# Turning a channel's factors by token with DVE block transposes and SyncE moves in place of TensorE transposes

## The chip, the core and the metric

One core of a Trainium2 chip runs the whole program. The metric is device time in microseconds (us) of one execution, the median of several runs. The engines are TensorE (PE in the rows; PEld is its weight load, which overlaps it), VectorE (DVE), ScalarE (ACT), GpSimd (POOL) and SyncE (SP, here the queue that issues DMA transfers; SPq in the rows).

## What is computed

The reference is an attention layer, a routed feed-forward layer ("f1"), a message layer, and the routed feed-forward layer again ("f2"), on 4 batches of 1024 tokens with 128 features. The change lies in the message layer alone, of which this is the core (z is the layer-normed input, 16 channels of rank 64):

```python
qz_u = z @ U.T * SCALE ; qz_v = z @ V.T * SCALE      # per batch: [16 channels, 1024 tokens, 64]
message_F = einsum('bcsr,bctr->bcst', qz_u, qz_v)    # [1024, 1024] per batch and channel
qh = sigmoid(message_F)
qh_v1 = einsum('bcst,bctr->bcsr', qh, qz_v)
qh_v2 = einsum('bcst,bcsr->bctr', qh, qz_u)
message_G = (qh_v1 @ U + qh_v2 @ V) * SCALE          # x = x + message_G
```

## The kernel before

`message_phase` goes through 64 channels (4 batches of 16); n is the channel's number and p = n % 2 names the buffer it uses. Batches 0 and 1 run channels 2 to 13 in a hardware loop of two channels a turn; the other channels are written out. Every engine has its own list of steps for a channel, in the order in which `body` writes them, and the engines meet only at semaphores: there is no scheduler, an engine that waits holds back everything behind it in its own list.

For one channel the steps are:

- **Factors.** TensorE (`factors`, L2262 to L2264) makes u and v of the channel as a tile of 128 rows (64 ranks of u, 64 of v) by 1024 tokens in PSUM (`unit`). ScalarE (`empty_factors`, L2448, L2449) copies it to `uv32` and to `own_hi`, its leading part; GpSimd (`low_factors`, L2562) forms the rest, `own_lo`.
- **Swapped factors.** The product u times v needs both halves on the same partitions, so a copy with u and v exchanged is kept in `swap_hi` and `swap_lo`. ScalarE writes `swap_hi` (`swap_high`, L2459 and L2460); SyncE moves `swap_lo` by two DMA transfers (`swap`, L2203 and L2204).
- **Factors by token.** The two later products need u and v with tokens on the partitions. TensorE turns `uv32` with 16 small transposes into `unit` (`by_token`, L2297 and L2299), and ScalarE copies the result to `tok[p]` (`empty_tokens`, L2454).
- **Forces and sigmoids.** Four rounds j of `forces` (L2317, 12 matmuls each) fill `f_ps`, ScalarE takes the sigmoid of each into `sig` (L2470, 2 a round).
- **Onto targets.** For each round, 8 matmuls with `tok` as weights and `sig` as the moving tile (L2330).
- **Turned sigmoids.** DVE transposes `sig` in 32 by 32 blocks into `turned[g]` (`turn`, L2696, 2 a round; g is 0 for rounds 0 and 1, and 1 for rounds 2 and 3). A transpose across the whole tile also needs the blocks moved between groups of 32 partitions: SyncE issues 16 DMA transfers for each g (`shuffle`, L2209), each from 32 partitions to 32 others, 4 KB a partition, into `sigT[g]`.
- **Onto sources.** For each g, 32 matmuls with `tok` as weights and `sigT[g]` as the moving tile (L2342). They run one channel later: `onto_sources(n - 1, 0)` and `onto_sources(n - 1, 1)` stand in channel n's list on TensorE.
- **Message.** ScalarE and DVE split the results (L2477, L2482, L2700, L2705), TensorE multiplies them with the channel's output weights (L2359), which GpSimd splits (L2571 to L2576) from `uv` and from `swapped_uv`, a copy of all 16 channels' weights with the halves exchanged that two DMA transfers make once at the start (L2197).

TensorE's list for channel n is: forces 0, onto targets 3 of n - 1, onto sources (n - 1, 0), forces 1, onto targets 0, factors of n + 1, forces 2, onto targets 1, onto sources (n - 1, 1), by token of n + 1, forces 3, onto targets 2, message of n - 1.

SyncE's list for channel n is: wait for DVE's turns of rounds 0 and 1, 8 moves of `shuffle(n, 0)`, the 2 moves of `swap(n + 1)`, 8 more moves of `shuffle(n, 0)`, wait for the turns of rounds 2 and 3, 16 moves of `shuffle(n, 1)`: 34 transfers a channel.

`turned[g]` and `sigT[g]` exist once each, so DVE's turn of round 0 (or 2) of channel n waits until the shuffle of the same g of channel n - 1 has landed.

Of the kernel before, what the change touches and what calls it, by code (L numbers as in the profile page):

```python
# [14 lines left out]
P = 128  # L15
# [3 lines left out]
HALF = 512  # L19
# [2021 lines left out]
def message_phase(nc, k):  # L2041

    PAIRS = TILES // 2
    SIDE = TILES // 2
    MOVES = 16
    CHANNELS = BATCH * CH
    LATE = ALL // HALVES
# [10 lines left out]
    with ExitStack() as ctx, ExitStack() as phase:  # L2058
# [12 lines left out]
        mean, spread, work, dev, rstd = (sb(n, [P, ALL]) for n in ("mean", "spread", "work", "dev", "rstd"))  # L2071
        swapped_uv = sb("swapped_uv", [P, CH * DIM])
        z = sb("z", [P, TILES, DIM])
# [5 lines left out]
        (own_hi, own_lo), (swap_hi, swap_lo) = ([[t[:, a, :] for t in both] for a in range(2)] for both in (own, swapped_uv_st))  # L2079
        tok = [sb(f"tok{i}", [P, 2, TILES, RANK]) for i in range(2)]  # L2080
        sig = [[sb(f"sig{i}{s}", [P, SEQ]) for s in range(2)] for i in range(2)]
# [14 lines left out]
        def route_tile(i):  # L2096
# [23 lines left out]
            sem(n) for n in ("link", "var_ready", "dev_ready", "z_ready", "z_full", "zT_high", "zT_ready"))  # L2120
        w_high, w_ready, uv_full, uv_taken, lo_ready, tok_full, tok_taken = (
            sem(n) for n in ("w_high", "w_ready", "uv_full", "uv_taken", "lo_ready", "tok_full", "tok_taken"))
        f_full, sig_ready, p2_done, turn_ready, p1_done = (
# [16 lines left out]
        sems.extend(k["sent", "f1"])  # L2140
        swapped = [sem(f"swapped{i}") for i in range(2)]
        high_swapped = sem("high_swapped")
        shuffled = [sem(f"shuffled{g}") for g in range(2)]
# [50 lines left out]
        @block.sync  # L2194
        def _(sp):
            for to, of in ((slice(0, RANK), slice(RANK, P)), (slice(RANK, P), slice(0, RANK))):
                sp.dma_start(swapped_uv[to, :], k["uv"][of, :]).then_inc(factors_swapped, 16)  # L2197

            def swap(m, p):

                sp.wait_ge(lo_ready, m + 1)
                dst, src = swap_lo[p], own_lo[p]
                sp.dma_start(dst[0:RANK, :].bitcast(F32), src[RANK:P, :].bitcast(F32)).then_inc(swapped[p], 16)  # L2203
                sp.dma_start(dst[RANK:P, HALF:SEQ].bitcast(F32), src[0:RANK, HALF:SEQ].bitcast(F32)).then_inc(swapped[p], 16)  # L2204
# [12 lines left out]

            swap(0, 0)
            for i, s in enumerate(scattered):
                sp.wait_ge(s, scattered_by(NB, i))  # L2220
            for g in range(2):
                bring_back(g)

            def body(b, c, n, p):
                if b == 0 and at(c, CH - 2):
                    sp.wait_ge(token_done, 2 * GTOK)
                    for g in range(2, GROUPS_LATE):
                        bring_back(g)
                sp.wait_ge(turn_ready, 8 * n + 4)
                shuffle(n, 0, range(2))  # L2230
                if not final(n):
                    swap(n + 1, 1 - p)
                shuffle(n, 0, range(2, 4))
                sp.wait_ge(turn_ready, 8 * n + 8)
                shuffle(n, 1, range(4))
            channels(sp, body)

        @block.tensor
        def _(pe):
# [48 lines left out]

            def by_token(m):

                pe.wait_ge(uv_taken, 2 * m + 2)
                for t in range(TILES):
                    for a in range(2):
                        rows = slice(a * RANK, (a + 1) * RANK)
                        to, part = unit[a][:, t * RANK:(t + 1) * RANK], tile_of(uv32[rows, :], t)
                        if t:
                            mm = pe.transpose(to, part, k["ident"][rows, rows])  # L2297
                        else:
                            mm = pe.matmul(to, part, k["ident"][rows, rows], start=True, stop=True)  # L2299
                        if t == TILES - 1:  # L2300
                            mm.then_inc(tok_full, 1)

            def forces(n, j, p):

                if j == 0:
                    pe.wait_ge(swapped[p], 16 * (n - p) + 32)
                    pe.wait_ge(high_swapped, n + 1)
                if not (first(n) and j == 0):
# [11 lines left out]
            def onto_targets(n, j, p):  # L2320

                if j == 0:
                    pe.wait_ge(tok_taken, 2 * n + 2)
                    if not first(n):
# [3 lines left out]
                for s in range(2):  # L2328
                    for h in range(2):
                        mm = pe.matmul(v2_ps[h * RANK:(h + 1) * RANK, :], tok[p][:, 0, j + s * SIDE, :],  # L2330
                                       sig[j % 2][s][:, h * HALF:(h + 1) * HALF], start=(j == 0 and s == 0), stop=(j == PAIRS - 1 and s == 1))
                mm.then_inc(p2_done, 1)

            def onto_sources(n, g, p):
# [5 lines left out]
                for jj in range(TILES):  # L2340
                    for h in range(2):
                        mm = pe.matmul(v1_ps[h * RANK:(h + 1) * RANK, g * 2 * P:(g + 1) * 2 * P], tok[p][:, 1, jj, :],  # L2342
                                       sigT[g][:, :, 2 * h:2 * h + 2, jj, :].rearrange("p i s a -> p s i a"), start=(jj == 0), stop=(jj == TILES - 1))
# [31 lines left out]
            factors(0, 0, 0, 0)  # L2375
            by_token(0)

            def body(b, c, n, p):
# [27 lines left out]
                if at(c, 1) and b:  # L2406
                    turn_message(b - 1)

                    pe.wait_ge(x_added, 2 * b)
                if not final(n):  # L2410
                    by_token(n + 1)
                forces(n, 3, p)
                onto_targets(n, 2, p)
                if not first(n):
                    if final(n):
                        message(n - 1, msg_added, 2 * (n - 2) + 1)
                    else:
                        message(n - 1, tok_taken, 2 * (n + 1) + 1)
                if at(c, CH - 2) and b + 1 < BATCH:
# [9 lines left out]
        def _(act):  # L2429
# [10 lines left out]
            def empty_factors(m, p):  # L2440

                if not first(m):

                    act.wait_ge(lo_ready, m)
                for i in range(2):
                    cols = slice(i * HALF, (i + 1) * HALF)
# [3 lines left out]

            def empty_tokens(m, p):
                for i in range(2):
                    act.wait_ge(tok_full, 2 * m + i + 1)
                    act.copy(tok[p][:, i, :, :].rearrange("p t r -> p (t r)"), unit[i][:, :]).then_inc(tok_taken, 1)  # L2454

            def swap_high(m, p):
# [58 lines left out]
            empty_factors(0, 0)  # L2515
            empty_tokens(0, 0)
            swap_high(0, 0)

            def body(b, c, n, p):
# [4 lines left out]
                if not first(n):  # L2524
                    high_targets(n - 1)
                    high_sources(n - 1, 0)
                if routed_at(b, c, SCALED_AT + 1):
                    act.wait_ge(half_var, 1)
# [14 lines left out]
                if not final(n):  # L2543
                    swap_high(n + 1, 1 - p)
                if not first(n):
                    high_sources(n - 1, 1)
                if not final(n):
                    empty_tokens(n + 1, 1 - p)
                sigmoids(n, 3)
                if at(c, CH - 2) and b + 1 < BATCH:  # L2550
# [7 lines left out]
        def _(pool):  # L2558
# [4 lines left out]

            def message_weights(n, c):
                if not first(n):

                    pool.wait_ge(fin_full, 2 * n)
                sides = [k["uv"][:, ds(c * DIM, DIM)], swapped_uv[:, ds(c * DIM, DIM)]]
                pool.tensor_tensor(passed[:, 0:1], k["ones"][:, 0:1], k["ones"][:, 0:1], ALU.add)  # L2569
# [38 lines left out]
            low_factors(0, 0)  # L2608
            pool.wait_ge(factors_swapped, 32)

# [16 lines left out]
        def _(dve):  # L2627
# [61 lines left out]
            def turn(n, j, s):  # L2689
# [163 lines left out]
            for m in range(2):  # L2853
                weights(m, m, m)
            low_z(0)

            def body(b, c, n, p):
# [24 lines left out]
                for s in range(2):  # L2882
                    turn(n, 2, s)
                if not first(n):
                    empty_sources(n - 1, 1)
# [119 lines left out]
```

## Time and profile before

| | us |
|---|---|
| median of 3 runs | 2883.33 (2882.63 to 2888.2) |
| the profiled execution | 2883.23 |
| its span, first to last instruction | 2881.5 |
| message layer: first matmul of L2317 to last start of L2359 | 1014.9 to 2614.7 |
| start of one channel's forces to the next one's | 24.35 in most channels |

The profiled execution's time is 1.73 us longer than its span and 0.1 us shorter than the median. A row of the timeline merges neighbouring instructions of one line: its start, the time from its start to the end of its last instruction, and xN for their number; what stands in brackets is the idle time of the engine before it and what ended that. On SyncE a row's instruction is the issue of a transfer, from the moment its waits are met until the queue can take the next; the transfer itself goes on after that.

### The profile page before, as it was taken

The page shows a single profiled execution, that of the slowest core. Times are in us where ns is not written, and L with a number is a line of the kernel's source. Part 1 is how long each engine was busy: PE and PEld are TensorE (multiplying, and loading weights), DVE is VectorE, ACT ScalarE, POOL GpSimd, SP SyncE. Part 2 cuts the span into 40 slices and gives each one's busy share as a digit, 9 for nine tenths or more (in the row PEclk, how much of TensorE's full clock was granted, in tenths as well). Part 3 has the DMA queues.
Part 4 walks back from the last instruction along what each step waited for, and adds up shares of the span by engine and source line. Part 5 has one row for each costly group of instructions (what it writes and reads, how often), then busy time and mean ns, then how long its engine had stood idle before and what let it go on. Part 6 is the DMA issues. An engine that isn't in the chain of part 4 may idle for free. (4 is left out here: it accounts for less than half of the span.)

```text
span 2881.5 us, 53224 instructions
## 1 busy us (share of the span) xinstructions
PE 2680.9 (93%) x18766; PEld 1684.9 (58%) x18766; DVE 1754.7 (61%) x3423; ACT 1602.5 (56%) x2674; POOL 805.3 (28%) x1176
## 2 busy tenths in 40 slices
PE   5899998998599889999999999999999999994997
PEld 3555565665488745555555555555555555553886
DVE  7677777774666655555655555555556655554666
ACT  2666666666644455555555556565565555554443
POOL 4142422322475311111111111122122122320742
PEclk8999999999699989999999999999999999997998
DMA  6500000001344268888878887777777788885222
GB/s 104 84 16 16 8 16 16 16 16 46 100 125 141 74 164 192 188 188 198 189 185 188 188 188 183 185 183 175 186 185 182 182 198 201 197 192 191 76 78 87
DMA packets 196858, 383.94 MB, mean 133 GB/s; under 512 B 45377, under 2 KB 109002, under 8 KB 195242
## 3 DMA queue, kind: packets, MB, share of 16 engines
q1 hardware_dynamic: 188010, 363.33, 52.9%
q0 software_dynamic: 8640, 17.84, 1.9%
q8 instruction: 130, 2.13, 0.3%
q14 instruction: 78, 0.64, 0.1%
HBM read 38.10 MB, written 39.86 MB: 27 GB/s over the span
## 5 line engine op out<-in xcount | busy, mean ns | idle before, releaser
L2696 DVE STREAM_TRANSPOSE m_turned<-m_sig 128x1024 f32<-128x1024 f32 x512 | 613.8, 1228 | 480.8 <-ACT m_sig L2470 470.5
L2470 ACT ACTIVATE m_sig<-m_f_ps 128x1024 f32<-128x1024 f32 x512 | 496.6, 1022 | 284.7 <-PE m_f_ps L2317 284.4
L2330 PE MATMUL m_v_ps<-m_sig,m_tok 128*64 128x512 f32 x2048 | 496.6, 606 | 0.0
L2342 PE MATMUL m_v_ps<-m_sigT,m_tok 128*64 128x256 f32 x4096 | 467.2, 381 | 8.0 <-DMA m_sigT<-m_turned 7.9
L1027 DVE TENSOR_REDUCE a_maxima<-a_bank 128x1 f32<-128x512 f32 (+4 forms) x624 | 366.9, 643 | 123.4 <-PE a_bank L624 73.5
L788 ACT ACTIVATE a_prob<-a_bank 128x512 f32<-128x512 f32 (+1 forms) x608 | 321.6, 584 | 191.6 <-PE a_bank L636 188.1
L2317 PE MATMUL m_f_ps<-m_swap,m_own 64*128 64x512 f32 x1536 | 417.5, 404 | 8.0 <-DMA m_swap<-m_own 4.6
L2317 PE MATMUL m_f_ps<-m_own,m_swap 64*128 64x512 f32 x1536 | 417.7, 404 | 0.0
L2342 PEld LDWEIGHTS m_v_ps<-m_sigT,m_tok 128*64 128x64 f32 x4096 | 293.7, 138 | 207.4 <-issue 63.4
L2562 POOL TENSOR_TENSOR m_own<-m_uv,m_own 128x1024 fp32r<-128x1024 f32 x64 | 152.1, 2377 | 732.1 <-ACT m_own L2449 732.1
L2317 PEld LDWEIGHTS m_f_ps<-m_swap,m_own 64*128 64x128 f32 x1536 | 270.5, 186 | 102.2 <-issue 46.9
L636 PE MATMUL a_bank<-a_qmT,k_apart 128*128 128x512 f32 (+3 forms) x768 | 262.9, 404 | 18.0 <-DVE a_maxima L1027 9.3
L2317 PEld LDWEIGHTS m_f_ps<-m_own,m_swap 64*128 64x128 f32 x1536 | 270.3, 186 | 6.0
L621 PE MATMUL a_bank<-k_apart,a_qT 128*128 128x512 f32 (+3 forms) x768 | 246.2, 381 | 24.2 <-DVE a_maxima L1027 9.8
L2330 PEld LDWEIGHTS m_v_ps<-m_sig,m_tok 128*64 128x64 f32 x2048 | 124.3, 136 | 238.9 <-issue 238.9
L2482 ACT CAST m_v1T_hi<-m_v_ps 128x256 fp32r<-128x256 f32 x128 | 47.7, 373 | 305.7 <-PE m_v_ps L2342 302.3
L2705 DVE TENSOR_TENSOR m_v1T_lo<-m_v_ps,m_v1T_hi 128x256 fp32r<-128x256 f32 x128 | 54.3, 424 | 241.0 <-ACT m_v1T_hi L2482 241.0
L1680 POOL DMA_INDIRECT back_rows<-f_y_rows,f_goes_to x142 | 138.7, 977 | 161.0 <-DVE f_y_rows L1963 147.1
L636 PEld LDWEIGHTS a_bank<-a_qmT,k_apart 128*128 128x128 f32 x768 | 130.5, 196 | 90.2 <-issue 64.3
L621 PEld LDWEIGHTS a_bank<-k_apart,a_qT 128*128 128x128 f32 x768 | 146.0, 201 | 56.9 <-DVE a_maxima L1027 21.8
L2569 POOL TENSOR_TENSOR m_passed<-ones 128x1 f32<-128x1 f32 x64 | 12.3, 192 | 525.5 <-PE m_unit L2359 525.5
L1500 PE MATMUL f_y_ps<-f_w_down,f_innerT 128*128 x1136 | 150.3, 275 | 1.4 <-DVE f_y_rows L1963 1.1
(454 smaller groups left out, 4247.2 us busy)
## 6 DMA issues: line engine op xcount, KB each, us to landing
m_sigT<-m_turned SPq DMA_DIRECT2D x2048, 128.0 KB, 2.3
m_swap<-m_own SPq DMA_DIRECT2D x64, 256.0 KB, 3.3
f_t_rows<-f_sent_rows SPq DMA_DIRECT2D x142, 65.0 KB, 1.9
f_sent_rows<-clear_rows SPq DMA_DIRECT2D x34, 260.0 KB, 9.4
k_apart<-a_kT SPq DMA_DIRECT2D x64, 128.0 KB, 2.4
m_swap<-m_own SPq DMA_DIRECT2D x64, 128.0 KB, 3.1
f_h<-back_rows SPq DMA_DIRECT2D x8, 512.0 KB, 5.6
rows<-back_rows SPq DMA_DIRECT2D x6, 512.0 KB, 4.3
```

What stands on the lines that cost most here:

```text
L621: mm = pe.matmul(out[:, i, :], qT[g % 2][:, qt * P:(qt + 1) * P], k_apart[g % 2][:, h + i, k0:k1], start=(i == 0 or not masked), stop=not ...
L636: mm = pe.matmul(out[:, i, :], k_apart[g % 2][:, h + i, j * P:(j + 1) * P], qmT[g % 2][:, q0:q1], start=True, stop=True)
L788: act.activation(prob[j % 2][:, h:h + heads, prob_cols(j, q0, q1)], src, ACT.Exp).then_inc(u.free(), 1)
L1027: dve.tensor_reduce(maxima[:, qt, h:h + heads, part], src, AX.X, ALU.max).then_inc(u.free(), 1)
L1500: mm = pe.matmul(y_ps[:, 0:DIM], innerT[p][:, ib * P:(ib + 1) * P], w_down[:, ds(e * INTER + ib * DIM, DIM)], start=(ib == 0), stop=(ib == ...
L1680: pool.indirect_dma_start(back_rows[:, :], bass.IndirectOffsetOnAxis(ap=goes_to[n % GOES][:, :], axis=0), y_rows[n % RESULTS][:, :], None) ...
L2317: mm = pe.matmul(f_ps[s][:, cols], tile_of(u[rows, :], j + s * SIDE), v[rows, cols], start=start, stop=stop)
L2330: mm = pe.matmul(v2_ps[h * RANK:(h + 1) * RANK, :], tok[p][:, 0, j + s * SIDE, :], sig[j % 2][s][:, h * HALF:(h + 1) * HALF], start=(j == ...
L2342: mm = pe.matmul(v1_ps[h * RANK:(h + 1) * RANK, g * 2 * P:(g + 1) * 2 * P], tok[p][:, 1, jj, :], sigT[g][:, :, 2 * h:2 * h + 2, jj, :].rea ...
L2470: act.activation(sig[j % 2][s][:, :], f_ps[s][:, :], ACT.Sigmoid).then_inc(sig_ready, 1)
L2562: pool.tensor_tensor(own_lo[p][:, :], uv32[:, :], own_hi[p][:, :].bitcast(F32), ALU.subtract).then_inc(lo_ready, 1)
L2696: dve.transpose(turned[g][:, :, q, :, :], sig[j % 2][s][:, :].rearrange("p (t j a) -> p j t a", j=4, a=STACK)).then_inc(turn_ready, 1)
```

## The change

- `by_token` leaves TensorE and `empty_tokens` leaves ScalarE. DVE turns `uv32` in 32 by 32 blocks into `turned_uv` (`turn_factors`, one instruction of the shape of L2696, between the turns of round 2 and the split of `onto_sources(n - 1, 1)`). Of the 16 blocks of 32 partitions by 256 elements, SyncE moves the 12 off the diagonal into `tok` (`by_token`, 1 KB a partition), and ScalarE copies the 4 on the diagonal (`keep_tokens`, behind the sigmoids of round 3).
- The layout of `tok` changes: the 64 columns that a matmul loads as weights lay next to each other, and now lie 8 elements (32 bytes) apart (`by_rank`).
- ScalarE also writes `swap_lo`, by two copies behind those of `swap_hi` (`swap_factors`); SyncE's two transfers for it go.
- `swapped_uv` holds one channel. ScalarE writes it by two copies of 64 by 128 in every channel (`swap_weights`), GpSimd's `message_weights` waits for that, and the two transfers at the start go.
- The 16 moves of `shuffle(n, 0)` stand together, and the 12 moves of `by_token(n + 1)` behind them, ahead of `shuffle(n, 1)`. They wait for `turn_factors(n + 1)` and for `onto_sources(n - 1, 1)`, which reads the `tok` buffer that they overwrite.

```diff
             def shuffle(n, g, groups):
...
+            def by_token(m, p):
+
+                sp.wait_ge(uv_turned, m + 1)
+                if not (isinstance(m, int) and m < 2):
+
+                    sp.wait_ge(p1_done, 2 * m - 2)
+                for i in range(4):
+                    for j in (j for j in range(4) if j != i):
+                        sp.dma_start(tok[p][j * STACK:(j + 1) * STACK, i, :, :],
+                                     turned_uv[i * STACK:(i + 1) * STACK, j, :, :]).then_inc(tok_moved, 16)
...
                 sp.wait_ge(turn_ready, 8 * n + 4)
-                shuffle(n, 0, range(2))
+                shuffle(n, 0, range(4))
                 if not final(n):
-                    swap(n + 1, 1 - p)
-                shuffle(n, 0, range(2, 4))
+                    by_token(n + 1, 1 - p)
                 sp.wait_ge(turn_ready, 8 * n + 8)
                 shuffle(n, 1, range(4))
...
+            def by_rank(tile, i, t):
+                return tile[:, 2 * i:2 * i + 2, :, t].rearrange("p q a -> p (q a)")
...
-                    pe.wait_ge(tok_taken, 2 * n + 2)
+                    pe.wait_ge(tok_moved, TOKEN_MOVES * n + TOKEN_MOVES)
+                    pe.wait_ge(tok_kept, n + 1)
...
-                        mm = pe.matmul(v2_ps[h * RANK:(h + 1) * RANK, :], tok[p][:, 0, j + s * SIDE, :],
+                        mm = pe.matmul(v2_ps[h * RANK:(h + 1) * RANK, :], by_rank(tok[p], 0, j + s * SIDE),
...
-                if not final(n):
-                    by_token(n + 1)
                 forces(n, 3, p)
...
+            def swap_factors(m, p):
 
                 act.wait_ge(uv_taken, 2 * m + 2)
                 act.copy(swap_hi[p][0:RANK, :], uv32[RANK:P, :])
-                act.copy(swap_hi[p][RANK:P, HALF:SEQ], uv32[0:RANK, HALF:SEQ]).then_inc(high_swapped, 1)
+                act.copy(swap_hi[p][RANK:P, HALF:SEQ], uv32[0:RANK, HALF:SEQ])
+                act.wait_ge(lo_ready, m + 1)
+                act.copy(swap_lo[p][0:RANK, :], own_lo[p][RANK:P, :].bitcast(F32))
+                act.copy(swap_lo[p][RANK:P, HALF:SEQ], own_lo[p][0:RANK, HALF:SEQ].bitcast(F32)).then_inc(swapped, 1)
...
+            def turn_factors(m):
+
+                dve.wait_ge(uv_taken, 2 * m + 2)
+                if not first(m):
+
+                    dve.wait_ge(tok_moved, TOKEN_MOVES * m)
+                    dve.wait_ge(tok_kept, m)
+                dve.transpose(turned_uv[:, :, :, :].rearrange("p j a t -> p j t a"), uv32[:, :].rearrange("p (t j a) -> p j t a", j=4, a=STACK)).then_inc(uv_turned, 1)
```

SyncE, the first of the two channels of the hardware loop, before (32x1024 is 32 partitions by 1024 elements; x8 is eight issues in a row):

```order
L2165 ISA
L2209 DMA m_sigT<-m_turned 32x1024 x8
L2201 REGISTER_ALU
L2203 DMA m_swap<-m_own 64x1024
L2204 DMA m_swap<-m_own 64x512
L2209 DMA m_sigT<-m_turned 32x1024 x8
L2234 REGISTER_ALU
L2209 DMA m_sigT<-m_turned 32x1024 x16
```

The same channel on SyncE with the change:

```order
L2166 ISA
L2200 DMA m_sigT<-m_turned 32x1024 x16
L2205 REGISTER_ALU
L2208 ISA
L2211 DMA m_tok<-m_turned_uv 32x256 x12
L2235 REGISTER_ALU
L2200 DMA m_sigT<-m_turned 32x1024 x16
```

Two moves of 64 partitions have gone, and 12 of 32 partitions by 256 elements stand behind the first 16 of the shuffle: 44 issues in place of 34.

ScalarE, from the sigmoids of round 2 to those of round 3 in the same channel, before:

```order
L2470 ACTIVATE m_sig<-m_f_ps 128x1024 x2
L2459 CAST m_swap<-m_uv 64x1024
L2460 CAST m_swap<-m_uv 64x512
L2480 REGISTER_ALU
L2482 CAST m_v1T_hi<-m_v_ps 128x256
L2454 COPY m_tok<-m_unit 128x512 x2
L2464 REGISTER_ALU
```

The same piece of ScalarE with the change, up to the copies behind the sigmoids of round 3:

```order
L2450 CAST m_swap<-m_uv 64x1024
L2451 CAST m_swap<-m_uv 64x512
L2452 REGISTER_ALU
L2453 CAST m_swap<-m_own 64x1024
L2454 CAST m_swap<-m_own 64x512
L2482 REGISTER_ALU
L2484 CAST m_v1T_hi<-m_v_ps 128x256
L2466 REGISTER_ALU
L2470 REGISTER_ALU
L2472 ACTIVATE m_sig<-m_f_ps 128x1024 x2
L2444 COPY m_tok<-m_turned_uv 32x256 x4
```

The two copies of `tok` ahead of the sigmoids have gone, two copies of `swap_lo` stand in front of L2484, and four short copies of `tok` behind the sigmoids.

## Rows read from the trace of the kernel before

**Rows 1.** Stretches: one channel, then SyncE's whole run of shuffles; columns in row one.

```profile
core 0: us, PE busy (x) PEld busy (x) DVE busy (x) ACT busy (x) POOL busy (x), PEclk, DMA share, GB/s
1177.82:1202.17 24.35, 24.35 (x188) 13.56 (x184) 12.68 (x16) 13.77 (x19) 4.42 (x7) 1.00 0.80 188
...
1026.30:2604.40 1578.10, 1564.88 (x11518) 870.82 (x11516) 864.37 (x1175) 901.71 (x1256) 325.03 (x491) 1.00 0.80 189
```

**Rows 2.** Timeline of SyncE, about one channel.

```profile
1176.61 23.04 SPq L2209 DMA_DIRECT2D m_sigT<-m_turned  x32
1199.77 0.53 SPq L2203 DMA_DIRECT2D m_swap<-m_own  x1
1200.34 0.60 SPq L2204 DMA_DIRECT2D m_swap<-m_own  x1
...
1183.58 9.51 SPq L2209 DMA_DIRECT2D m_sigT<-m_turned  x15
...
1194.69 4.97 SPq L2209 DMA_DIRECT2D m_sigT<-m_turned  x8
```

**Rows 3.** Waits of SyncE in one channel (1176.8 to 1201.2): total us, times, longest.

```profile
SPq L2209 <- DVE m_turned L2696: 2.8, 2, 1.5
```

**Rows 4.** Waits of SyncE in the whole run of shuffles: total us, times, longest.

```profile
SPq L2209 <- DVE m_turned L2696: 151.6, 110, 12.5
```

**Rows 5.** Issues by line, whole trace: ns min/median/max; second row: L2209's us to landing.

```profile
L2209 SPq DMA_DIRECT2D m_sigT<-m_turned x2048: 507/592/2130, 1026.3 to 2603.8; - x187
...
DMA to landing us min/median/max: 2.2/2.3/3.9
...
L2203 SPq DMA_DIRECT2D m_swap<-m_own x64: 461/591/2002, 1011.3 to 2563.9; - x64
...
L2204 SPq DMA_DIRECT2D m_swap<-m_own x64: 590/600/1407, 1011.8 to 2564.5; - x64
```

**Rows 6.** Timeline of SyncE at the program's start: issues that read from HBM.

```profile
2.38 0.25 SPq L187 DMA_DIRECT2D vec_row<-in_L_attn_a_kln_b_dram  x1
...
3.38 0.43 SPq L191 DMA_DIRECT2D w_qkv<-in_L_attn_a_Wk_dram  x1
3.85 0.43 SPq L191 DMA_DIRECT2D w_qkv<-in_L_attn_a_Wv_dram  x1
```

**Rows 7.** Timeline of TensorE around the transposes by token.

```profile
1197.93 3.62 PE L2342 MATMUL m_v_ps<-m_sigT,m_tok 128*64 128x256 f32 x32
1201.48 0.44 PE L2299 MATMUL m_unit<-ident,m_uv 64*128 64x64 f32 x4
1201.75 0.60 PE L2297 MATMUL m_unit<-ident,m_uv 64*128 64x64 f32 x14
1202.17 0.47 PE L2317 MATMUL m_f_ps<-m_own,m_swap 64*128 64x512 f32 x1
```

**Rows 8.** Timeline of DVE there: round 2's turns and what follows.

```profile
1197.40 2.37 DVE L2696 STREAM_TRANSPOSE m_turned<-m_sig 128x1024 f32<-128x1024 f32 x2 [2.31 <-ACT m_sig L2470]
1202.00 0.43 DVE L2705 TENSOR_TENSOR m_v1T_lo<-m_v_ps,m_v1T_hi 128x256 fp32r<-128x256 f32 x1 [2.23 <-ACT m_v1T_hi L2482]
```

**Rows 9.** Timeline of TensorE at the layer's end: a group of L2342 behind a wait.

```profile
2606.23 6.25 PE L2342 MATMUL m_v_ps<-m_sigT,m_tok 128*64 128x256 f32 x32 [6.53 <-DMA m_sigT<-m_turned]
```

**Rows 10.** Weight loads of L2342 in one channel: busy us, mean ns, idle before.

```profile
L2342 PEld LDWEIGHTS m_v_ps<-m_sigT,m_tok 128*64 128x64 f32 x64 | 4.6, 137 | 3.2 <-issue 1.1
```

**Rows 11.** Timeline of ScalarE in the same channel.

```profile
1184.46 1.94 ACT L2470 ACTIVATE m_sig<-m_f_ps 128x1024 f32<-128x1024 f32 x2 [2.95 <-PE m_f_ps L2317]
...
1198.31 1.04 ACT L2459 CAST m_swap<-m_uv 64x1024 fp32r<-64x1024 f32 x1
1199.37 0.62 ACT L2460 CAST m_swap<-m_uv 64x512 fp32r<-64x512 f32 x1
1201.60 0.37 ACT L2482 CAST m_v1T_hi<-m_v_ps 128x256 fp32r<-128x256 f32 x1 [1.61 <-PE m_v_ps L2342]
```

**Rows 12.** Timeline of GpSimd there: the low part of the factors.

```profile
1196.12 2.37 POOL L2562 TENSOR_TENSOR m_own<-m_uv,m_own 128x1024 fp32r<-128x1024 f32 x1 [10.96 <-ACT m_own L2449]
```

More of the change, by code:

```diff
@@ L2079, in message_phase @@
         (own_hi, own_lo), (swap_hi, swap_lo) = ([[t[:, a, :] for t in both] for a in range(2)] for both in (own, swapped_uv_st))
-        tok = [sb(f"tok{i}", [P, 2, TILES, RANK]) for i in range(2)]
+        turned_uv = sb("turned_uv", [P, 4, STACK, TILES])
+        tok = [sb(f"tok{i}", [P, 4, STACK, TILES]) for i in range(2)]
         sig = [[sb(f"sig{i}{s}", [P, SEQ]) for s in range(2)] for i in range(2)]
@@ L2140, in message_phase @@
         sems.extend(k["sent", "f1"])
-        swapped = [sem(f"swapped{i}") for i in range(2)]
-        high_swapped = sem("high_swapped")
+        swapped, tok_moved = sem("swapped"), sem("tok_moved")
         shuffled = [sem(f"shuffled{g}") for g in range(2)]
@@ L2195, in _ @@
         def _(sp):
[L2196 to L2204, printed above, removed]
             def shuffle(n, g, groups):
@@ L2287, in count @@
                 pe.matmul(unit[1][:, ROUTE:2 * ROUTE], k["ones"][:, :], flat, start=True, stop=True).then_inc(counts_full, 1)
[L2289 to L2301, printed above, removed]
+            def by_rank(tile, i, t):
+                return tile[:, 2 * i:2 * i + 2, :, t].rearrange("p q a -> p (q a)")
             def forces(n, j, p):
                 if j == 0:
-                    pe.wait_ge(swapped[p], 16 * (n - p) + 32)
-                    pe.wait_ge(high_swapped, n + 1)
+                    pe.wait_ge(swapped, n + 1)
                 if not (first(n) and j == 0):
@@ L2341, in onto_sources @@
                     for h in range(2):
-                        mm = pe.matmul(v1_ps[h * RANK:(h + 1) * RANK, g * 2 * P:(g + 1) * 2 * P], tok[p][:, 1, jj, :],
+                        mm = pe.matmul(v1_ps[h * RANK:(h + 1) * RANK, g * 2 * P:(g + 1) * 2 * P], by_rank(tok[p], 1, jj),
                                        sigT[g][:, :, 2 * h:2 * h + 2, jj, :].rearrange("p i s a -> p s i a"), start=(jj == 0), stop=(jj == TILES - 1))
@@ L2417, in body @@
                     else:
-                        message(n - 1, tok_taken, 2 * (n + 1) + 1)
+                        message(n - 1, uv_taken, 2 * (n + 1) + 1)
                 if at(c, CH - 2) and b + 1 < BATCH:
@@ L2449, in empty_factors, with keep_tokens, swap_weights @@
                     act.copy(own_hi[p][:, cols], unit[i][:, :]).then_inc(uv_taken, 1)
[L2451 to L2456, printed above, removed]
+            def keep_tokens(m, p):
+                act.wait_ge(uv_turned, m + 1)
+                for i in range(4):
+                    rows = slice(i * STACK, (i + 1) * STACK)
+                    ins = act.copy(tok[p][rows, i, :, :], turned_uv[rows, i, :, :])
+                ins.then_inc(tok_kept, 1)
+            def swap_factors(m, p):
                 act.wait_ge(uv_taken, 2 * m + 2)
                 act.copy(swap_hi[p][0:RANK, :], uv32[RANK:P, :])
-                act.copy(swap_hi[p][RANK:P, HALF:SEQ], uv32[0:RANK, HALF:SEQ]).then_inc(high_swapped, 1)
+                act.copy(swap_hi[p][RANK:P, HALF:SEQ], uv32[0:RANK, HALF:SEQ])
+                act.wait_ge(lo_ready, m + 1)
+                act.copy(swap_lo[p][0:RANK, :], own_lo[p][RANK:P, :].bitcast(F32))
+                act.copy(swap_lo[p][RANK:P, HALF:SEQ], own_lo[p][0:RANK, HALF:SEQ].bitcast(F32)).then_inc(swapped, 1)
+            def swap_weights(n, c):
+                if not first(n):
+                    act.wait_ge(fin_w_ready, n)
+                act.copy(swapped_uv[0:RANK, :], k["uv"][RANK:P, ds(c * DIM, DIM)])
+                act.copy(swapped_uv[RANK:P, :], k["uv"][0:RANK, ds(c * DIM, DIM)]).then_inc(factors_swapped, 1)
             def sigmoids(n, j):
@@ L2515, in _ @@
             empty_factors(0, 0)
[L2516 to L2517 removed]
+            swap_factors(0, 0)
+            keep_tokens(0, 0)
             def body(b, c, n, p):
@@ L2543, in body @@
                 if not final(n):
-                    swap_high(n + 1, 1 - p)
+                    swap_factors(n + 1, 1 - p)
                 if not first(n):
                     high_sources(n - 1, 1)
+                sigmoids(n, 3)
                 if not final(n):
-                    empty_tokens(n + 1, 1 - p)
-                sigmoids(n, 3)
+                    keep_tokens(n + 1, 1 - p)
                 if at(c, CH - 2) and b + 1 < BATCH:
@@ L2855, in _ @@
             low_z(0)
+            turn_factors(0)
             def body(b, c, n, p):
@@ L2883, in body @@
                     turn(n, 2, s)
+                if not final(n):
+                    turn_factors(n + 1)
                 if not first(n):
```

16 lines of the change are left out of this document (9 added, 7 removed).

## The prediction, made before the change was run

> **What bounds the kernel now.** First the stretches, because only the message layer changes. In one channel TensorE is busy for all of its 24.35 us at the full granted clock (1.00), DVE for 12.68, ScalarE for 13.77 and GpSimd for 4.42; over the 1578 us in which shuffles are issued TensorE is busy for 1565 [rows 1]. So today the layer runs at TensorE's pace. But that table leaves out SyncE, which counts as busy nowhere; its own timeline has to be read beside it. There the shuffle's issues follow each other almost without a gap for 23 us of a channel, then come the two transfers of `swap_lo`, then the next shuffle [rows 2]. The waits of SyncE show how much room it has: 2.8 us of a 24.35 us channel [rows 3], 151.6 us of the whole run [rows 4]. SyncE is the second bound, 2.8 us behind TensorE, and the change takes work from the first and gives work to the second.
>
> **The price of one issue.** Fifteen shuffle moves in a row last 9.51 us, and the last of them is busy for 0.592 [rows 2, 5]: (9.51 - 0.59) / 14 = 0.637 us from one issue to the next. Check: 34 issues at 0.637 are 21.7 us, and 24.35 - 2.8 = 21.55. It doesn't go by the bytes: a shuffle move (32 partitions of 4 KB, 128 KB) has a median of 592 ns, L2203 (64 partitions, 256 KB) 591, L2204 (64 partitions, 128 KB) 600 [rows 5]. An issue that ends a wait is shorter, 507 ns, L2209's least [rows 5].
>
> **The change on SyncE.** A channel loses 2 issues and gains 12: 44 in place of 34. The new moves are 32 partitions of 1 KB, SBUF to SBUF like the rows above, and since double the bytes and double the partitions change nothing there, I price them at 0.637 too. Then a channel needs 44 x 0.637 = 28.0 us of SyncE, against 24.35 now. The other end of this price is taken from the cheapest issues in the trace: those that read many rows from HBM follow each other at 3.85 - 3.38 = 0.47 us, and one that moves a single row is busy for 0.25 us [rows 6], some 0.29 with a gap of 0.04 as between the shuffle's issues. I take 0.637, because source, target and partitions are those of L2209, and keep 0.47 for the range.
>
> For the whole layer: shuffles are issued from 1026.3 to 2604.4, 1578.1 us [rows 1, 5]. Waits are 151.6 of it [rows 4], so 1426.5 us go to 2048 + 2 x 63 + 2 = 2176 issues (the last two bring rows back from the layer before): 0.656 each. The 0.019 above 0.637 are single issues of up to 2.1 us [rows 5], some 41 us in all, which I leave as they are. The change adds 10 x 63 = 630 issues, 401 us, and fills the waits, -151.6. The 110 issues that ended those waits lose their shorter form, 110 x 0.085 = 9 us. Sum: 401 - 152 + 9 = **+258 us**. If the long issues grow with the number of issues, 630 x 0.019 = 12 us come on top.
>
> **Whether SyncE then ever waits.** The shuffle waits for turns whose chain (forces, sigmoids, DVE) is as long as before; today SyncE comes on average 1.4 us too early (2.8 us, 2 waits) [rows 3], and with ten more issues it comes later. So those waits go, and what is late next is TensorE, waiting for the shuffle and for `tok`. The new wait, of the token moves, holds back 12 moves and the 16 of the next shuffle behind them, so it has to be weighed. It asks for DVE's `turn_factors` and for `onto_sources(n - 1, 1)`. Even at today's pace DVE ends round 2's turns at 1199.77, one more turn of 1.2 us ends at 1201.0, and TensorE's group ends at about 1201.5 [rows 7, 8]. SyncE comes there behind 16 issues that begin at 1194.69 [rows 2], at 1194.7 + 10.2 = 1204.9. It costs nothing.
>
> **TensorE.** The 16 transposes go: from 1201.48 to the next forces at 1202.17 [rows 7], 0.69 us a channel, so TensorE needs 23.66. This gain is worth nothing while SyncE needs 28.0; TensorE gets 4.3 us of idle time a channel. If it stands still for long, its clock falls: behind a wait of 6.53 us at the layer's end a group of L2342 takes 6.25 us [rows 9] in place of 3.62 [rows 7]. Paid once in each channel that is 2.63 us, 26.3 in all, still under 28.0.
>
> `tok` is now loaded as weights with its elements 32 bytes apart, which no row shows. Today the 64 loads of L2342 cover 4.6 us of a channel, 72 ns each, beside matmuls that follow each other at 3.62 / 32 = 113 ns [rows 7, 10]. At twice the time a load would take 144 ns and the group would be load-bound, 64 x 0.031 = 2.0 us a channel: hidden under the 4.3. From below it is zero. At the other end, loads of 137 ns [rows 10] that overlap nothing, 64 x 0.137 = 8.8 us, would make TensorE the bound again. I take the hidden case, since loads overlap matmuls throughout today. The Trainium skill (Advanced Engine Details and Errata, Memory Cachelines) says that an SBUF access which goes to another 16-byte line each time pays a penalty, and 32 bytes is such a step; it speaks against this layout, and no run here shows its size.
>
> **ScalarE, DVE, GpSimd.** ScalarE gains two copies of `swap_lo` like those of `swap_hi`, 1.04 + 0.62 us, and six short copies, none above the 0.37 of L2482: at most 3.9 us on 13.77 [rows 1, 11], and the token copies go. GpSimd's low part is there at 1196.12 + 2.37 = 1198.49 [rows 12], before ScalarE ends its high copies at 1199.99, so the added wait is over when it comes; the two copies end at 1201.65, beside L2482 at 1201.60 [rows 11]. The four copies of `tok` stand ahead of 2.95 us of idle time [rows 11]. DVE's added turn falls into 2.23 us of idle time [rows 8]; were its strided writing to take double, 2.4 us, it would still lie inside the 28. GpSimd's new wait is for a copy made a channel earlier. All at nothing; their cover is the layer's own pace.
>
> **The rivals.**
> *A. Issues are no bound (faster).* If a move of 1 KB rows issues in under (23.66 - 32 x 0.637) / 12 = 0.27 us, TensorE stays the bound and its 0.69 us count: 63 x 0.69 = 43 us, 2840. For it: a single-row issue is busy for 0.25 us [rows 6]. Against it: no issue with many rows comes near that, and three shapes of SBUF moves cost the same [rows 5]. The Trainium skill (DMA: Bandwidth & Descriptors, Issuing engines are not separate DMA queues) says that the time to start a transfer is usually small beside the transfer; by that only bytes would count, 12 x 32 = 384 KB against 256 + 128 now, and the time would be this rival's. The trace disagrees as far as sums go: 0.59 us is small beside the 2.3 us of a landing, but one queue issues them one behind the other.
> *B. A cheaper issue, still bound.* At the HBM rows' 0.47 us [rows 6] a channel needs 20.4 + 5.6 = 26.0: 12 x 0.167 x 63 = 126 us less than my sum, 3015. At 0.29 it is 23.9, the point where nothing measurable happens.
> *C. The strided weights bound TensorE.* From 4.3 us a channel on they decide. At three times 72 ns, 64 x 0.103 = 6.6 us, a channel takes 30.3 us: 63 x 5.9 = 372 us more than now, 3255.
>
> **How the numbers follow.** The profiled execution is 2883.2 us, 0.1 below the median of the runs shown, so nothing is to be shifted: 2883.2 + 258 = 3141, and 3153 with more long issues. SyncE's queue as bound at about 0.637: 0.78. B, between 2890 and 3100: 0.09. C: 0.05. A: 0.06. A price near 0.29, within 0.2%, which is about what a measurement of this kernel can tell from no change: 0.02. So slower 0.92, same 0.02, faster 0.06. The range goes from B's bound, 3015, to 3190, which leaves 35 us above for long issues and a little of C.
>
> **What would show it.** In the changed profile SyncE's issues should stand without a wait through the layer, 44 to a channel and 28 us from one channel's forces to the next; the token moves' median should be about 590 ns; TensorE should wait for the shuffle's landing in front of L2342's second group, with some 3 to 4 us of idle time a channel; the weight loads of `tok` show C directly. It is wrong if the token moves issue in 0.3 us or less, if the waits of SyncE don't vanish, or if TensorE is still busy for the whole channel.

## The result, and the profile after

| us | before | after |
|---|---|---|
| median of 8 runs each | 2883.48 | 3154.99 (3148.73 to 3160.37) |
| ratio after to before | | 1.0938 (interval 1.0926 to 1.095) |
| the profiled execution | 2883.23 | 3151.47 |
| SyncE's run of shuffles, first issue to end of the last | 1578.1 | 1846.3 |

The profiled executions differ by 268.2 us, and so do the two runs of shuffles: all of the loss lies between the first and the last shuffle. The ratios of this document leave out one execution of the kernel before, which took 3427.23 us at a granted clock of 0.741, where the others of its session had 0.965 or more.

The stretches, which answer to [rows 1] (one channel, then the whole run of shuffles; the columns are those of row one):

```profile
core 0: us, PE busy (x) PEld busy (x) DVE busy (x) ACT busy (x) POOL busy (x), PEclk, DMA share, GB/s
1228.00:1255.95 27.95, 24.29 (x162) 15.86 (x162) 14.56 (x16) 17.27 (x27) 4.42 (x7) 1.00 0.71 163
1026.00:2872.30 1846.30, 1636.62 (x10378) 1022.80 (x10374) 985.57 (x1238) 1070.95 (x1633) 324.28 (x491) 0.95 0.69 161
```

No engine of the table is full any more. TensorE has 3.66 us of idle time in this channel, where it had none, and the DMA engines are less busy than before (0.71 against 0.80). A reader who stops at these columns finds no bound at all. SyncE's timeline has it (start, time to the end of the last, count), beside [rows 2]:

```profile
1209.63 7.47 SPq L2211 DMA_DIRECT2D m_tok<-m_turned_uv  x12
1217.22 20.29 SPq L2200 DMA_DIRECT2D m_sigT<-m_turned  x32
1237.70 7.48 SPq L2211 DMA_DIRECT2D m_tok<-m_turned_uv  x12
1245.29 20.55 SPq L2200 DMA_DIRECT2D m_sigT<-m_turned  x32
```

From one group of token moves to the next it is 28.07 us, with 44 issues back to back; from the second group on, the layer's distances lie between 28.0 and 30.5, 28.9 on average. The waits of SyncE, then of TensorE, over the whole layer (total us, times, longest), beside [rows 4]:

```profile
SPq L2200 <- DVE m_turned L2699: 12.8, 15, 5.8
```

```profile
PE m_v_ps L2332 <- DMA m_sigT<-m_turned: 188.6, 62, 6.6
PE m_v_ps L2320 <- DMA m_tok<-m_turned_uv: 14.3, 16, 2.4
```

The waiting has changed sides. SyncE waited 151.6 us for DVE's turns and now waits 12.8; TensorE now waits once a channel, in front of the second group of "onto sources" (L2332, before L2342), for moves that SyncE issued too late. DVE waits for them too, 376.9 us in 65 times where it had 10.2 in 6, since its next turn writes the `turned` that they read. The issues by line (ns min/median/max), beside [rows 5]:

```profile
L2200 SPq DMA_DIRECT2D m_sigT<-m_turned x2048: 507/591/2262, 1026.0 to 2871.7; - x187
...
L2211 SPq DMA_DIRECT2D m_tok<-m_turned_uv x768: 507/591/1724, 1010.5 to 2838.0; - x192
```

A token move of 32 KB costs SyncE what a shuffle move of 128 KB costs. TensorE's timeline, beside [rows 7], and the weight loads of one channel, beside [rows 10]:

```profile
1200.71 5.31 PE L2332 MATMUL m_v_ps<-m_sigT,m_tok 128*64 128x256 f32 x32 [2.20 <-DMA m_sigT<-m_turned]
...
1214.24 3.62 PE L2332 MATMUL m_v_ps<-m_sigT,m_tok 128*64 128x256 f32 x32
...
1229.14 3.74 PE L2332 MATMUL m_v_ps<-m_sigT,m_tok 128*64 128x256 f32 x32 [2.66 <-DMA m_sigT<-m_turned]
```

```profile
L2332 PEld LDWEIGHTS m_v_ps<-m_sigT,m_tok 128*64 128x64 f32 x64 | 6.5, 197 | 4.2 <-issue 3.9
```

A load with its elements 32 bytes apart takes 197 ns in place of 137, but the group without a wait still takes 3.62 us. Behind a wait it takes 3.74 or 5.31. The last two places are DVE's added turn, beside [rows 8], and ScalarE's new copies, beside [rows 11]:

```profile
1231.43 2.07 DVE L2708 STREAM_TRANSPOSE m_turned_uv<-m_uv 128x1024 f32<-128x1024 f32 x1
```

```profile
1228.31 1.04 ACT L2453 CAST m_swap<-m_own 64x1024 fp32r<-64x1024 f32 x1
1229.37 0.62 ACT L2454 CAST m_swap<-m_own 64x512 fp32r<-64x512 f32 x1
...
1236.41 1.63 ACT L2444 COPY m_tok<-m_turned_uv 32x256 f32<-32x256 f32 x4
```

Both engines stay far from full in the stretch above (14.56 and 17.27 of 27.95).

### The profile page after: what moved, and what is told of

Same layout as the page of the kernel before. It is cut to its first block and busy times, and to the rows that moved or that the text cites. A ratio compares the mean times of both kernels' runs of the same rounds, so it can differ in the third digit from the quotient of the medians.

```text
span 3149.7 us, 52321 instructions
## 1 busy us (share of the span) xinstructions
PE 2756.2 (88%) x17614; PEld 1839.3 (58%) x17614; DVE 1878.7 (60%) x3487; ACT 1775.2 (56%) x3058; POOL 804.6 (26%) x1176
## 5 line engine op out<-in xcount | busy, mean ns | idle before, releaser
L2699 DVE STREAM_TRANSPOSE m_turned<-m_sig 128x1024 f32<-128x1024 f32 x512 | 613.8, 1228 | 673.3 <-DMA m_sigT<-m_turned 376.9
L2332 PE MATMUL m_v_ps<-m_sigT,m_tok 128*64 128x256 f32 x4096 | 554.6, 431 | 188.7 <-DMA m_sigT<-m_turned 188.6
L2332 PEld LDWEIGHTS m_v_ps<-m_sigT,m_tok 128*64 128x64 f32 x4096 | 424.2, 203 | 355.3 <-issue 180.4
L2320 PE MATMUL m_v_ps<-m_sig,m_tok 128*64 128x512 f32 x2048 | 513.8, 623 | 14.7 <-DMA m_tok<-m_turned_uv 14.3
L2565 POOL TENSOR_TENSOR m_own<-m_uv,m_own 128x1024 fp32r<-128x1024 f32 x64 | 151.6, 2368 | 753.3 <-ACT m_own L2437 753.3
L2484 ACT CAST m_v1T_hi<-m_v_ps 128x256 fp32r<-128x256 f32 x128 | 47.7, 372 | 482.4 <-PE m_v_ps L2332 482.4
L2320 PEld LDWEIGHTS m_v_ps<-m_sig,m_tok 128*64 128x64 f32 x2048 | 186.7, 202 | 224.2 <-issue 197.3
```

The source lines that it names most:

```text
L2320: mm = pe.matmul(v2_ps[h * RANK:(h + 1) * RANK, :], by_rank(tok[p], 0, j + s * SIDE), sig[j % 2][s][:, h * HALF:(h + 1) * HALF], start=(j ...
L2565: pool.tensor_tensor(own_lo[p][:, :], uv32[:, :], own_hi[p][:, :].bitcast(F32), ALU.subtract).then_inc(lo_ready, 1)
```

## The experiments

The theory is that SyncE's list of issues sets the pace at some 0.64 us an issue, whatever an issue carries. The rivals are that the moves cost by what they carry, that the strided weights or the new work on ScalarE and DVE hold the channel up, or that the change does harm in some other place of its order. In the expectations the kernels are named by what differs.

**Fewer moves.** `no_moves` issues none of the token moves from channel 2 on and leaves out SyncE's waits for them, `six_moves` issues six of twelve behind the same waits; all the rest of the change stays.

```diff
             def by_token(m, p):
 
+                if not (isinstance(m, int) and m < 2):
+                    return
                 sp.wait_ge(uv_turned, m + 1)
-                if not (isinstance(m, int) and m < 2):
-
-                    sp.wait_ge(p1_done, 2 * m - 2)
```

> The changed kernel, but from channel 2 on the 12 token moves are left out (the off-diagonal blocks of tok keep those of channels 0 and 1, so that part of the message is not computed from the right channel); DVE's turn, ScalarE's copies, the strided weights and all else stay. Issue-queue theory: SyncE has 32 issues a channel, 32 x 0.637 = 20.4 us, TensorE bounds again at 24.35 - 0.69 + about 0.25 (in the changed profile each of the four L2320 groups takes 0.06 us longer) = 23.9: 2883 - 0.45 x 63 = about 2855. Rival (strided weights, or ScalarE's and DVE's longer lists, make the loss): stays above 3050.

> The changed kernel with 6 of the 12 token moves from channel 2 on (the other six blocks of tok are not renewed). Issue-queue theory: 38 issues, 38 x 0.637 = 24.2 us a channel, just above TensorE's 23.9: 3155 - 6 x 62 x 0.637 = about 2918, down to 2880 if long issues fall too. Rival (one step, the wait for the token moves as such costs): near 3150.

Measured: 2865.51 us without (0.9939 of before, 0.992 to 0.9958), 2916.79 with six (1.0116, 1.0091 to 1.0141). The waits of SyncE and a stretch of `no_moves`:

```profile
SPq L2207 <- DVE m_turned L2705: 205.3, 120, 5.7
```

```profile
1200.00:1223.91 23.91, 23.91 (x164) 15.79 (x164) 14.70 (x16) 16.46 (x25) 4.43 (x8) 1.00 0.77 176
```

Without the moves SyncE has its waits back, more than before the change, and TensorE is full again, at 23.91 us a channel. So the strided weights, DVE's turn and ScalarE's copies leave TensorE the bound; what the change loses, it loses by these twelve issues. The last six cost 3154.99 - 2916.79 = 238 us over 62 channels, 3.84 us a channel, 0.640 each; the first six only 51, since they first fill SyncE's slack. `no_moves` came out 10 us above what was expected. Its channel 0 still holds 44 issues on SyncE (the moves for channel 1), and the first two channels, counted from one start of "onto targets" to the next, took 25.19 and 29.47 us where before the change they took 22.24 and 24.34: 8 us of it.

**The same number of moves, with less in them.** From channel 2 on `tiny_moves` moves 32 bytes a partition in place of 1 KB, `one_row_moves` one partition in place of 32; the rest of `tok` is not renewed.

```diff
+                    for i, j in ((i, j) for i in range(4) for j in range(4) if i != j):
+                        sp.dma_start(tok[p][j * STACK:(j + 1) * STACK, i, 0, :],
+                                     turned_uv[i * STACK:(i + 1) * STACK, j, 0, :]).then_inc(tok_moved, 16)
+                    return
...
+                    for i, j in ((i, j) for i in range(4) for j in range(4) if i != j):
+                        sp.dma_start(tok[p][j * STACK:j * STACK + 1, i, :, :],
+                                     turned_uv[i * STACK:i * STACK + 1, j, :, :]).then_inc(tok_moved, 16)
+                    return
```

> The changed kernel with all 12 token moves, but from channel 2 on each carries 32 bytes a partition in place of 1 KB (most of tok is not renewed). Issue-queue theory: the price is the issue's, not the bytes': unchanged, 3150 within 10. Rival (the bytes or the DMA engines bound): toward 2900.

> The changed kernel with all 12 token moves, but from channel 2 on each is one partition of 1 KB in place of 32 (most of tok is not renewed). If the price of an issue comes with its partitions, it is near the 0.25 + 0.04 us of a single-row issue: 20.4 + 12 x 0.29 = 23.9 us a channel, about 2870. If the price is the instruction's alone: 3150.

Measured: 3150.24 us (1.0926, 1.09 to 1.0951) and 3148.85 us (1.0921, 1.0894 to 1.0947). The issues by line, of the first and of the second:

```profile
L2217 SPq DMA_DIRECT2D m_tok<-m_turned_uv x744: 507/591/1937, 1067.1 to 2839.0; - x186
```

```profile
L2217 SPq DMA_DIRECT2D m_tok<-m_turned_uv x744: 497/589/1680, 1064.6 to 2838.5; - x186
```

A thirty-second of the bytes saves nothing, whichever way it is cut. (By the packet counts of the profiles, 223322 and 211418 against 187606 in `no_moves`, a move of one partition is still 32 packets, and a move of 32 partitions 48.) The cheap issues of [rows 6] do not carry over to moves within SBUF.

**The issues alone, in the kernel before.** Ten spare moves of 8 bytes a partition are added to SyncE's list: behind the swap, between the halves of `shuffle(n, 0)` (`before_10_more`), or behind the whole of it (`before_10_behind`, where the change has its own).

```diff
                     swap(n + 1, 1 - p)
+                    if not first(n):
+                        sp.wait_ge(spare_moved, SPARE * n)
+                    for i in range(10):
+                        sp.dma_start(spare[0:STACK, i, :], spare[STACK:2 * STACK, i, :]).then_inc(spare_moved, 16)
                 shuffle(n, 0, range(2, 4))
...
                 shuffle(n, 0, range(2, 4))
+                if not final(n):
+                    if not first(n):
+                        sp.wait_ge(spare_moved, SPARE * n)
+                    for i in range(10):
+                        sp.dma_start(spare[0:STACK, i, :], spare[STACK:2 * STACK, i, :]).then_inc(spare_moved, 16)
                 sp.wait_ge(turn_ready, 8 * n + 8)
```

> The kernel before with 10 more transfers a channel on SyncE, of 32 partitions by 8 bytes between two pieces of a spare tile, behind the two of swap_lo; no other engine waits for them and all else is as before, so the output is whole. Issue-queue theory: 44 issues, 28.0 us a channel as in the changed kernel, about 3145 (3130 to 3160). Rival (the changed kernel's time needs its new waits, its strided weights or its longer lists as well): below 3050.

> As the kernel before with 10 more small transfers a channel on SyncE, but behind the whole of shuffle (n, 0), where the changed kernel has its token moves, and not between its two halves. Theory: between the halves they put off the landing of shuffle (n, 0) by 12 issues, so TensorE's onto sources (n - 1, 0), the forces and the turns behind it come late and SyncE waits some 1.5 us a channel on top of its 28.0 (that run's SyncE waited 109.8 us); behind both halves those waits go and 28.0 us a channel are left: about 3145 (3130 to 3160). Rival (the added transfers themselves cost more than 0.63 us each): near 3240 again.

Measured: 3244.71 us (1.126, 1.124 to 1.1281), 100 above what was expected, and 3153.32 us (1.0934, 1.0914 to 1.0955). The waits of `before_10_more` on SyncE and on TensorE:

```profile
SPq L2212 <- DVE m_turned L2705: 109.8, 58, 12.5
```

```profile
PE m_v_ps L2350 <- DMA m_sigT<-m_turned: 259.9, 65, 7.5
```

The miss shows that the place in the list counts. In `before_10_more` SyncE still waits 109.8 us for turns, so its queue is not full, and yet TensorE waits longer than with the change. The spare moves hold back the second half of `shuffle(n, 0)` and TensorE gets that group late; that this in turn delays the turns for which SyncE asks next is read from the lists. Behind the shuffle these waits of SyncE are nearly gone:

```profile
SPq L2212 <- DVE m_turned L2706: 16.7, 10, 12.5
```

They are 93 us less, and the kernel is 91 us faster. There the same ten moves give the time of the whole change, 3153.32 against 3154.99, in a kernel that still turns its factors on TensorE and swaps by DMA.

**The other parts alone.** `strided_alone` is the kernel before with the 32-byte layout of `tok`; `swaps_only` is the kernel before with `swap_lo` written by ScalarE and the two moves gone from SyncE.

```diff
-        tok = [sb(f"tok{i}", [P, 2, TILES, RANK]) for i in range(2)]
+        tok = [sb(f"tok{i}", [P, 4, STACK, TILES]) for i in range(2)]
...
+                act.copy(swap_lo[p][0:RANK, :], own_lo[p][RANK:P, :].bitcast(F32))
+                act.copy(swap_lo[p][RANK:P, HALF:SEQ], own_lo[p][0:RANK, HALF:SEQ].bitcast(F32)).then_inc(high_swapped, 1)
...
-                sp.dma_start(dst[0:RANK, :].bitcast(F32), src[RANK:P, :].bitcast(F32)).then_inc(swapped[p], 16)
-                sp.dma_start(dst[RANK:P, HALF:SEQ].bitcast(F32), src[0:RANK, HALF:SEQ].bitcast(F32)).then_inc(swapped[p], 16)
```

> The kernel before with the changed layout of tok alone: TensorE's transposes and ScalarE's two copies stay, the copies write 32 bytes apart, the matmuls load 32 bytes apart. If the loads are exposed as the changed kernel's timeline shows (0.06 us behind each of the four L2320 groups, nothing in L2332): 24.35 + 0.25 = 24.6 us a channel, 2883 + 16 = about 2899. If they are hidden altogether: 2883. If ScalarE's strided copies come late on top: over 2910.

> The kernel before with swap_lo written by ScalarE and SyncE's two transfers for it left out; tokens by TensorE as before. SyncE has 32 issues, 20.4 us; TensorE bounds at 24.35 as before: 2883 within 6, if ScalarE's 1.66 us more are hidden. Rival (ScalarE's copies delay its sigmoids and TensorE behind them): over 2895.

Measured: 2899.5 us (1.0064, 1.005 to 1.0078) and 2883.32 us (1.0007, 0.9998 to 1.0016). A stretch of about one channel of `strided_alone`:

```profile
1200.00:1224.60 24.60, 24.60 (x184) 16.54 (x182) 12.64 (x16) 14.71 (x20) 4.44 (x7) 1.00 0.80 187
```

Where TensorE is the bound the layout costs it some 0.25 us a channel (24.58 in most channels against 24.35, and more in some), 63 x 0.25 = 16 us. The copies of `swap_lo` cost nothing that the measurement can tell, and two issues fewer gain nothing while TensorE is full.

**The moves on two queues.** `act_split` does all that the change does, but SyncE issues 4 of the 12 moves, and ScalarE 4 behind its copies of `tok` and 4 behind round 0's sigmoids of the channel that uses them. `act_ten` leaves SyncE 2 and gives ScalarE 5 and 5.

```diff
+    SP_MOVES = [(0, 1), (0, 2), (0, 3), (1, 0)]
+    ACT_EARLY = [(1, 2), (1, 3), (2, 0), (2, 1)]
+    ACT_LATE = [(2, 3), (3, 0), (3, 1), (3, 2)]
...
+            def act_moves(m, p, pairs):
+                for i, j in pairs:
+                    act.dma_start(tok[p][j * STACK:(j + 1) * STACK, i, :, :],
+                                  turned_uv[i * STACK:(i + 1) * STACK, j, :, :]).then_inc(tok_moved, 16)
```

> The changed kernel with 4 of the 12 token moves on SyncE and 8 issued from ScalarE's own queue, 4 behind keep_tokens and 4 behind high_targets in the next channel; nothing left out. SyncE has 36 issues, 22.9 us, ScalarE 17.3 + 8 x 0.6 = 22.1 us, TensorE 23.9 and so the bound: 2883 - 0.44 x 63 = about 2855, faster than both kernels. Rival (issues on ScalarE hold back its sigmoids, or two issuing queues hinder each other): 2890 or more.

> act_split with 2 token moves on SyncE and 10 on ScalarE (5 behind keep_tokens, 5 behind high_targets). act_split's channels are 23.91 us in the hardware loops but 24.5 to 25.6 in many of the written-out ones of the last batch, where SyncE's single long issues leave its 36 issues no room. If that is what keeps act_split at 2866, 34 issues (21.7 us) give back up to 10 us: about 2857. If ScalarE's longer list is next (16.5 us busy, and 10 issues in it): 2866 or more.

Measured: 2865.92 us for `act_split` (0.9944, 0.9931 to 0.9958), 2880.81 us for `act_ten` (0.9995, 0.9986 to 1.0004). `act_split`: one channel, ScalarE's timeline in it, and its issues by line:

```profile
1200.00:1223.91 23.91, 23.91 (x164) 15.77 (x162) 14.69 (x17) 16.46 (x26) 4.43 (x7) 1.00 0.83 194
```

```profile
1205.07 0.59 ACT L2488 CAST m_v2T_hi<-m_v_ps 128x512 fp32r<-128x512 f32 x1
1205.09 2.54 ACTq L2453 DMA_DIRECT2D m_tok<-m_turned_uv  x4
1208.45 0.37 ACT L2493 CAST m_v1T_hi<-m_v_ps 128x256 fp32r<-128x256 f32 x1 [2.79 <-PE m_v_ps L2335]
```

```profile
L2453 ACTq DMA_DIRECT2D m_tok<-m_turned_uv x512: 514/613/1885, 1010.4 to 2557.9; - x171
```

With 36 issues on SyncE the loss is gone: the kernel is 289 us faster than the changed one, and 0.56% faster than the one before. ScalarE pays 613 ns an issue, four of them in a place where it waited 2.79 us for TensorE anyway. A gain of 63 x (24.35 - 23.91) = 28 us would stand there if every channel gained as much as this one; it is some 16 (0.56% of 2881). A part of what is missing lies in the last batch. From 2326 to 2475 us SyncE waits for nothing, and its groups of token moves come (2455.76 - 2331.89) / 5 = 24.8 us apart, against TensorE's 23.91: there 36 issues, single long ones among them, are the bound again. `act_ten` was to give these channels room, 2857 us in all. It has more room on SyncE (waits of 142.1 us, 96 times, against 29.9, 26 times), but is slower. Its row of TensorE's waits, which in `act_split` reads 1.2 us in 3 times:

```profile
PE m_v_ps L2323 <- DMA m_tok<-m_turned_uv: 19.5, 37, 2.0
```

The fifth late issue makes `tok` itself late for "onto targets": 19.5 us of waits in place of 1.2, against 2875.8 - 2865.0 = 10.8 us between the two profiled executions and 14.9 between the medians. In one channel the five late issues end at 1207.08 + 3.09 = 1210.17 us, and "onto targets" starts at 1212.37, when the last has landed. By these figures `act_ten` is limited by how early ScalarE comes to these moves.

**Weights next to each other again.** `close` is the changed kernel, and `act_split_close` is `act_split`, with the 64 columns of a load adjacent; DVE writes `turned_uv` in the same order, and each move then writes 8 pieces of 128 bytes a partition.

```diff
-        tok = [sb(f"tok{i}", [P, 4, STACK, TILES]) for i in range(2)]
+        tok = [sb(f"tok{i}", [P, TILES, 4, STACK]) for i in range(2)]
...
-                        sp.dma_start(tok[p][j * STACK:(j + 1) * STACK, i, :, :],
+                        sp.dma_start(tok[p][j * STACK:(j + 1) * STACK, :, i, :],
```

> The changed kernel with that layout of tok, all 12 moves on SyncE. Issue-queue theory: 44 issues bound, the weights' stride changes nothing, 3150 within 10. If an issue of 256 pieces costs more: above 3170. Rival (strided weights cost something in the changed kernel): about 16 us less, 3135.

> act_split with tok laid out so that the 64 weights of a load lie next to each other: each token move then writes 8 pieces of 128 bytes a partition. Theory: loads fall from 197 to 137 ns, the 0.06 us behind each L2320-type group go, TensorE 23.66 us a channel: act_split's 2866 - 0.25 x 63 = about 2850, if an issue with 256 pieces still costs 0.6 us. Rival (the price of an issue goes with its pieces): 2866 or more.

Measured: 3172.88 us (1.1002, 1.0981 to 1.1023) and 2867.82 us (0.9943, 0.9929 to 0.9957). The first is above the 3170 named for dearer issues; the second is 18 above what was expected, and where its rival had it. The weight loads of `act_split_close`, and the issues of `close`:

```profile
L2335 PEld LDWEIGHTS m_v_ps<-m_sigT,m_tok x4096: 132/137/230, 1037.5 to 2596.9; 128*64 128x64 f32 x196
```

```profile
L2211 SPq DMA_DIRECT2D m_tok<-m_turned_uv x768: 585/611/1969, 1006.2 to 2860.9; - x192
```

The loads are back at 137 ns, so it was the stride that had lengthened them. But a move in 256 pieces is issued in 611 ns in place of 591, and TensorE waits 28.3 us for `tok` where it waited 14.3. With SyncE as bound, 12 x 0.020 x 63 = 15 us of the 18 that `close` is slower by would be these issues. In `act_split_close`, where a move is issued in 618 ns on SyncE and 642 on ScalarE, what the loads give back and what the issues cost cancel within the measurement.

## Why the prediction was right, and where its terms were off

**SyncE as the bound: right.** 3141 was forecast, 3154.99 measured, in the range; the change on SyncE (+258) was +268.2 in the profiled executions. 28.0 us a channel, without long issues, stands against 28.07 in the channel shown and 28.9 on average, where they are in; 0.637 an issue against (7.47 - 0.59) / 11 = 0.625 for the token moves by themselves and 0.640 from `six_moves`. The experiments show the cause: `before_10_behind` gives the whole loss by issues alone, and `act_split` takes it away by moving issues alone.

**The term that was mis-sized: the waits.** The step took all 151.6 us of SyncE's waits as filled. 12.8 of them stayed, 5.8 in one wait in the first channels. The issues themselves take 1846.3 - 12.8 = 1833.5 us, against 1426.5 + 401 + 9 = 1836.5 forecast. So +258 - 3 + 13 = +268: the difference is the waits that stayed. The 12 us for more long issues, which the prediction added as an alternative, came to the right total by the wrong road: 1833.5 / 2806 = 0.653 an issue, against 0.656 before.

**The price from both sides.** The lower end, 0.47 or 0.29 from the rows that read from HBM, is refuted by `one_row_moves`: one row within SBUF is issued in 589 ns. With it rivals A and B fall. (B's lower point was also misplaced: 0.29 gives 23.9 us a channel, 63 x 0.45 = 28 us faster than before; no change would lie at (24.35 - 20.4) / 12 = 0.33.) The Trainium skill (DMA: Bandwidth & Descriptors, Issuing engines are not separate DMA queues) says that starting transfers from several engines saves only the time of initiating them, usually small beside the transfer. For one token move the trace agrees, 0.59 us against 1.8 from issue to landing; but 44 issues in one list are the bound here, and 8 of 12 on ScalarE are worth 289 us, at the same bytes.

**TensorE's gain is worth nothing while SyncE is the bound: right,** but it was sized at 0.69 us a channel, and is 24.35 - 23.91 = 0.44 in `no_moves` and `act_split`. The strided weights take the other 0.25. The step that looked for them looked only at L2342's group, which indeed stays at 3.62 us; they show at the four groups of 8 matmuls a channel (L2320, 2.00 us in place of 1.94), and `strided_alone` has the 0.25 by itself. Rival A's time would then have been 2883.2 - 63 x 0.44 = 2855, not 2840. Rival C is refuted, in size: 197 ns in place of the 137 per load, not twice or three times. The Trainium skill (Advanced Engine Details and Errata, Memory Cachelines) expects a penalty when each access goes to another 16-byte line; the trace agrees, with 60 ns a load.

**The idle time and the clock.** 4.3 us a channel was forecast for TensorE's idle time; 3.66 are there, because TensorE has 0.25 us more to do and some groups run slower. At 5.31 us for 3.62 the group behind a wait of 2.20 us loses 1.7 us, within the 2.63 allowed, and the same group behind a wait of 2.66 in the next channel only 0.12. Behind the first wait the granted clock is 0.50 (1.2 GHz) from 1201 to 1204 us, behind the second 1.00 (2.4 GHz) throughout; why the two differ no run here shows. Over the run of shuffles it is 0.95 where it was 1.00. All of it lies under SyncE's issues, as said.

**DVE and ScalarE: right that they cost nothing.** `no_moves` keeps all their new work, and TensorE is full there. The turn took 2.07 us, near the doubled 2.4 that was allowed, not the 1.2 put down for it. ScalarE's four copies of `tok` took 0.40 us each, over the 0.37 allowed. `swaps_only` shows the copies of `swap_lo` at nothing, within 0.2%.

## What to carry to other kernels

Count the issues on each queue for one turn of the loop and multiply by the distance from one start to the next; compare that with the fullest engine, because no busy column shows it. On such a queue a transfer cut into more and smaller ones was paid for by number, not by bytes (591 ns for 32 KB and for 1 KB), and it also delays all that stands behind it in the list: the same ten moves cost 9.3% in one place and 12.6% in another. Before giving such a change up, put part of the issues on an engine that waits there anyway, only as many as come through before their reader needs them.

## What the runs showed that was not expected

- The price of a move within SBUF was nearly constant: 591 ns for 32 partitions of 4 KB, of 1 KB and of 32 bytes, 589 for a single partition. Only many pieces raised it, to 611 with 256 of 128 bytes.
- A weight load lengthened by 60 ns stayed hidden in a row of 32 matmuls of 256 columns (3.62 us either way), and showed as 0.06 us at each group of 8 matmuls of 512, four groups a channel.
- DVE's transpose of the factors takes 2.02 us (median) with its written elements 32 bytes apart. In `close`, where they lie next to each other, it takes 1.20.
